# Output projection of a causal attention block in seven products over pairs of tiles, with the value weights split in quarters

**Profiler page.** The page is one execution under the profiler, slowest core; times in us unless marked ns, Lnnn a source line. Parts: engine busy times, 40 slices in busy tenths (PEclk is TensorE's granted clock), DMA queues, the critical chain, the costliest instruction groups (busy, mean ns, idle before and its releaser), DMA issues.

```text
span 1438.5 us, 31390 instructions; the slowest of 8 cores (1434.6 to 1438.5 us)
## 1 busy us (share of the span) xinstructions
PE 1413.9 (98%) x12652; PEld 1055.9 (73%) x12652; DVE 757.4 (53%) x1075; ACT 355.8 (25%) x472; POOL 70.8 (5%) x134
## 2 busy tenths in 40 slices
PE   5999999999999999999999999999999999999997
PEld 3887887766676778888646888746888745888743
DVE  6887664554444332756413666514665613575613
ACT  5553432311121111322201222201232301232201
POOL 0000000000000000100002000002000002000002
PEclk9999999999999999999999999999999999999999
DMA  9459864798766356955779555679555679655543
GB/s 272 155 126 287 248 174 137 169 284 218 221 168 170 95 173 193 267 153 155 209 221 295 155 154 153 197 214 306 164 155 153 183 223 293 182 155 152 148 131 117
DMA packets 82319, 274.28 MB, mean 191 GB/s; under 512 B 9345, under 2 KB 9601, under 8 KB 78466
## 3 DMA queue, kind: packets, MB, share of 16 engines
q1 hardware_dynamic: 65810, 195.46, 44.7%
q0 software_dynamic: 14496, 73.41, 19.5%
q10 hardware_dynamic: 1872, 3.41, 0.9%
HBM read 222.43 MB, written 68.68 MB: 202 GB/s over the span
## 4 chain that ended last, share of the span: by engine, by line
PE 95%; DVE 2%; issue 1%; ACT 1%; DMA 0%; DVEq 0%; POOLq 0%; ACTq 0%
PE ps L520 93%; PE ps L645 1%; PE ps L528 1%; ACT xt L1325 0%; DMA xt<-x 0%; DVE wql L870 0%; DVE xr L921 0%; DVE st L877 0%; DVE st L878 0%; ACT wqh L1308 0%; ACT qst L1307 0%; DVE qst L937 0%; ACT xr L1307 0%; DVE wvl L866 0%; DVE vspan L1021 0%
## 5 line engine op out<-in xcount | busy, mean ns | idle before, releaser
L520 PE MATMUL ps<-xs,ring 128*128 128x256 f16 x5376 | 587.5, 273 | 0.0
L520 PEld LDWEIGHTS ps<-xs,ring 128*128 128x128 f16 x5376 | 526.0, 98 | 61.7
L520 PE MATMUL ps<-ring,hA_hi 128*128 128x512 f16 x672 | 254.7, 379 | 0.0
L520 PE MATMUL ps<-ring,hA_lo 128*128 128x512 f16 x672 | 254.7, 379 | 0.0
L520 PE MATMUL ps<-xr,wqh 128*128 128x128 f16 x1728 | 147.0, 219 | 1.5 <-DVE q_s L956 1.5
L520 PE MATMUL ps<-xr,wql 128*128 128x128 f16 x864 | 145.8, 219 | 0.0
L520 PEld LDWEIGHTS ps<-xr,wqh 128*128 128x128 f16 x1728 | 133.5, 98 | 4.5 <-issue 1.6
L520 PEld LDWEIGHTS ps<-ring,hA_lo 128*128 128x128 f16 x672 | 65.8, 98 | 78.9
L520 PEld LDWEIGHTS ps<-ring,hA_hi 128*128 128x128 f16 x672 | 65.8, 98 | 78.8
L1307 ACT ACTIVATE hA_hi<-fh 128x1536 f16<-128x1536 f32 (+1 forms) x48 | 81.3, 1693 | 50.4 <-DVE fh L1181 50.4
L520 PE MATMUL ps<-pT_hi,v_hi 128*128 128x128 f16 x544 | 92.0, 219 | 0.8 <-issue 0.8
(11 more groups left out here) (165 smaller groups left out, 1535.2 us busy)
## 6 DMA issues: line engine op xcount, KB each, us to landing
ring<-wst_scr SPq DMA_DIRECT2D x252, 512.0 KB, 3.8
xs_scr<-xr POOLq DMA_DIRECT2D x8, 1792.0 KB, 8.1
xs<-xs_scr POOLq DMA_DIRECT2D x8, 1792.0 KB, 18.0
pb<-wprep POOLq DMA_DIRECT2D x13, 1024.0 KB, 10.6
wst_scr<-tb SPq DMA_DIRECT2D x52, 256.0 KB, 4.2
wst_scr<-pb SPq DMA_DIRECT2D x39, 256.0 KB, 3.6
xt<-x SPq DMA_DIRECT2D x16, 512.0 KB, 8.4
sscr<-stl SPq DMA_DIRECT2D x16, 512.0 KB, 4.5
```

Of the source, the lines that this page charges most:

```text
L520: return te.matmul(out, lhsT, rhs, start=start, stop=stop, skip_group_check=shared)
```

**Starting point.**

- time, median of 3 runs: 1439.53 us
- the profiled execution's own time: 1440.29 us
- span of its slowest core: 1438.5 us
- TensorE busy (PE): 1413.9 us, 98%
- VectorE busy (DVE): 757.4 us, 53%
- ScalarE busy (ACT): 355.8 us, 25%
- PE busy in 0 to 25 us: 10.58 us
- PE busy in 280 to 400 us: 120.00 us
- PE busy in 470 to 1400 us: 929.72 of 930 us
- PE busy from 1420 us to the end: 11.08 of 18.50 us
- DVE and ACT busy in 300 to 350 us: 22.88 and 9.19 us

**Reference program.**

```python
def _L0_attn_ref(x, w_qkv, w_out, b_out):
    scale = DIM_INNER ** (-0.5)            # DIM_INNER 512, x is (8, 2048, 1024)
    qkv = jnp.einsum('bnd,ed->bne', x, w_qkv)
    q, k, v = jnp.split(qkv, 3, axis=-1)
    sim = jnp.einsum('bid,bjd->bij', q, k) * scale
    ...
    sim = jnp.where(causal[None], sim, -jnp.finfo(sim.dtype).max)
    attn = jax.nn.softmax(sim, axis=-1)
    out = jnp.einsum('bij,bjd->bid', attn, v)
    return jnp.einsum('bnd,od->bno', out, w_out) + b_out
...
    gate = jnp.einsum('bsd,hd->bsh', x, wg)     # wg, wu, wd: int8-like weights / 127, hidden 3072
    up = jnp.einsum('bsd,hd->bsh', x, wu)
    h = jax.nn.silu(gate) * up
    return jnp.einsum('bsh,dh->bsd', h, wd)
...
    xn = _layernorm(x, axis=-1)
    s = _L0_attn_ref(xn, L0_attn_w_qkv, L0_attn_w_out, L0_attn_b_out)
    g = _silu(_L0_ffn_ref(xn, L0_ffn_w_gate, L0_ffn_w_up, L0_ffn_w_down))
    x = x + s * g
    return x
```

**Patch.** The output projection works on pairs of neighbouring tiles (rows of the even tile and of the odd tile as the two block rows), with seven products of 2 chunks x 3 matmuls instead of eight. The blocks of the output weights are loaded, summed and split into hi and lo for this. Because the two tiles of a pair now share products, each row of probabilities is multiplied by its reciprocal sum before the transposes, on ScalarE, and no longer when the projection is taken out of PSUM. Transposes use one PSUM bank instead of two, and values are interleaved with them by groups of four. The first product of the feed-forward part is issued inside the last pair's projection. The value weights come in three pieces (2, 2 and 4 chunks) and are rounded and split in four of two chunks instead of two of four; in the third pair two unit sums move behind the sum of product 7; the last block of the output is finished and stored in two halves, on the SyncE queue.

```diff
-SP = 16.0
-SG = 1.0 / 16.0
+SP = 8192.0
+SG = 16.0 / (SA * SP)
 SD = 64.0
 SH = 1.0 / 512.0
+KP = 1.0 / (16.0 * SD)
...
+PSTEPS = [1, 2, 6, 5, 7, 3, 4]
+WSTEPS = [5, 6, 7, 1, 2, 3, 4]
...
-    EARLY_SUMS = {(2, "b"): ((0, 0), (0, 1)), (2, "c"): ((0, 2), (0, 3)),
+    EARLY_SUMS = {(2, "b"): ((0, 0), (0, 1)), (2, "e"): ((0, 2), (0, 3)),
                   (3, "a"): ((1, 0), (1, 1)), (3, "b"): ((1, 2), (1, 3)),
                   (3, "c"): ((2, 0), (2, 1), (2, 2), (2, 3)),
                   (4, "b"): ((3, 0), (3, 1)), (4, "c"): ((3, 2), (3, 3)),
                   (5, "b"): ((4, 0), (4, 1)), (5, "c"): ((4, 2), (4, 3)),
-                  (7, "b"): ((5, 0), (5, 1), (5, 2), (5, 3))}
+                  (7, "d"): ((5, 0), (5, 1), (5, 2), (5, 3))}
...
+    def p_done(p, pr):
+        return on["pr_mm"], 7 * p + PSTEPS.index(pr) + 1
+
+    def p_bank(p, pr):
+        last = p == NP - 1
+        if pr in (1, 2):
+            return 4 if last else 7
+        if pr in (5, 3):
+            return 7
+        return 6 if last else 5
+
+    def pT_of(i):
+        return pT[i % 2] if i else pT_first
...
-        for h in range(2):
-            sy.dma_start(out=wvf[:, 4 * h:4 * h + 4], in_=wq_r[:, 4 * h:4 * h + 4, 1024:1536]).then_inc(on[f"dWv{h}"], 16)
+        for n, c in enumerate(WV_PIECES):
+            sy.dma_start(out=wvf[:, c], in_=wq_r[:, c, 1024:1536]).then_inc(on[f"dWv{n}"], 16)
...
+        last = len(all_blk) - 1
+        ti, hb = all_blk[last]
+        for half in range(2):
+            cs = slice(256 * half, 256 * half + 256)
+            sy.wait_ge(on["o_add"], last + 1 + half)
+            sy.dma_start(out=o_q[ti, hb][:, cs], in_=d_s1[1][:, cs]).then_inc(on["dEnd"], 16)
...
-            te.wait_ge(on["sm_exp"], i + 1)
-            before = turn_before(i, g)
-            if before is None and g:
-                te.wait_ge(on["x4q"], NP - 2)
-            elif before is None:
+            te.wait_ge(on["sm_nrm"], i + 1)
+            if i == 0:
                 te.wait_ge(on["v_lo"], 2 * NP)
             else:
-                te.wait_ge(on["p_lo"], before)
+                te.wait_ge(on["p_lo"], turn_no[i, g])
             pf = pf_first[i] if i < 2 else pfull[i % 2]
             for j in range(4 * g, min(4 * g + 4, i + 1)):
-                ins = te.transpose(bank(4 + g % 2)[:, (j - 4 * g) * 128:(j - 4 * g + 1) * 128], pf[:, j * 128:(j + 1) * 128], ident)
+                ins = te.transpose(bank(4)[:, (j - 4 * g) * 128:(j - 4 * g + 1) * 128], pf[:, j * 128:(j + 1) * 128], ident)
             ins.then_inc(on["tr_mm"], 1)
 
-        def values(i):
-            if i:
-                te.wait_ge(on["oa_lo"], i)
-            else:
+        def values(i, g):
+            if g == 0 and i:
+                te.wait_ge(on["oa_f"], i)
+            elif g == 0:
                 te.wait_ge(on["qk_lo"], 4 * NP - 3)
-            for j in range(i + 1):
-                if j % 4 == 0:
-                    te.wait_ge(on["p_lo"], turn_no[i, j // 4] + 1)
+            te.wait_ge(on["p_lo"], turn_no[i, g] + 1)
+            for j in range(4 * g, min(4 * g + 4, i + 1)):
                 for m in range(KQ):
                     o = bank(6)[:, m * 128:(m + 1) * 128]
                     ds = slice(m * 128, (m + 1) * 128)
-                    for q, (va, pa) in enumerate(three([vtk[0][:, j, ds], vtk[1][:, j, ds]], [pT[i % 2][0][:, j], pT[i % 2][1][:, j]])):
+                    for q, (va, pa) in enumerate(three([vtk[0][:, j, ds], vtk[1][:, j, ds]], [t[:, j] for t in pT_of(i)])):
                         ins = mm(o, va, pa, j == 0 and m == 0 and q == 0, j == i and q == 2, shared=True)
-            ins.then_inc(on["av_mm"], 1)
-
-        def project(i, n2):
-            cols = slice(n2 * 512, (n2 + 1) * 512)
-            te.wait_ge(on["oa_lo"], i + 1)
-            if i == 0 and n2 == 0:
-                te.wait_ge(on["wo_lo"], KQ)
-                te.wait_ge(on["x3q"], NP - 2)
-            elif i + 1 < NT:
-                te.wait_ge(on["pj_st"], 2 * i + n2)
+            if g == blocks(i) - 1:
+                ins.then_inc(on["av_mm"], 1)
+
+        def project(p, pr):
+            last = p == NP - 1
+            if pr == 1:
+                te.wait_ge(on["oe_lo"], p + 1)
+                if p == 0:
+                    te.wait_ge(on["x3q"], NP - 2)
+                elif last:
+                    te.wait_ge(on["p_lo"], len(turn_order))
+                else:
+                    te.wait_ge(on["x3q"], NP - 2 + p)
+            elif pr == 2:
+                te.wait_ge(on["s1q"], NP - 2 + p + 1)
+            elif pr == 6:
+                te.wait_ge(on["sum_lo"], NP + p + 1)
+                if p == 0:
+                    te.wait_ge(on["x4q"], NP - 2)
+                elif last:
+                    te.wait_ge(on["oa_f"], NT)
+                else:
+                    te.wait_ge(on["x4q"], NP - 2 + p)
+            elif pr == 5:
+                if last:
+                    te.wait_ge(on["x3q"], NP - 2 + p)
+                else:
+                    te.wait_ge(on["c11p"], p + 1)
+            elif pr == 7:
+                te.wait_ge(on["u2q"], NP - 2 + p + 1)
+            elif pr == 3:
+                te.wait_ge(on["s15q"], NP - 2 + p + 1)
             else:
-                te.wait_ge(on["p_lo"], len(turn_order))
-            oa = oaT[i % 2]
-            for kc in range(KQ):
-                for q, (a, w) in enumerate(three([oa[0][:, kc], oa[1][:, kc]], [wo[0][:, kc, cols], wo[1][:, kc, cols]])):
-                    ins = mm(bank(pj_bank(i, n2)), a, w, kc == 0 and q == 0, kc == KQ - 1 and q == 2)
-            ins.then_inc(on["pj_mm"], 1)
+                te.wait_ge(on["x7q"], NP - 2 + p + 1)
+            if p == 0:
+                te.wait_ge(on["wq_lo"], 8 + WSTEPS.index(pr) + 1)
+            for kc in range(2):
+                acts = [oaop[:, hl, LEFT[pr], kc * 128:(kc + 1) * 128] for hl in range(2)]
+                for q, (a, w) in enumerate(three(acts, [t[:, kc] for t in wo[pr]])):
+                    ins = mm(bank(p_bank(p, pr)), a, w, pr in (1, 6, 5) and kc == 0 and q == 0, kc == 1 and q == 2, shared=True)
+            ins.then_inc(on["pr_mm"], 1)
...
-        for i in range(NT):
-            if 0 < i and i + 1 < NT:
+        values(0, 0)
+        for i in range(1, NT):
+            p = i // 2 - 1
+            turn(i, 0)
+            if i + 1 < NT:
                 scores(i + 1)
-            if i:
-                for g in range(min(2, blocks(i))):
-                    turn(i, g)
-                project(i - 1, 0)
-                for g in range(2, blocks(i)):
-                    turn(i, g)
-            values(i)
-            if i:
-                project(i - 1, 1)
-        project(NT - 1, 0)
-        project(NT - 1, 1)
+            if blocks(i) > 1:
+                turn(i, 1)
+            if p >= 0:
+                for pr in ((5, 7) if i % 2 else (1,)):
+                    project(p, pr)
+            for g in range(blocks(i)):
+                values(i, g)
+                if g + 2 < blocks(i):
+                    turn(i, g + 2)
+            if p >= 0:
+                for pr in ((3, 4) if i % 2 else (2, 6)):
+                    project(p, pr)
+        project(NP - 1, 1)
+        product(0, 0, 0)
+        for pr in PSTEPS[1:]:
+            project(NP - 1, pr)
...
-            c = slice(4 * h, 4 * h + 4)
+            c = slice(2 * h, 2 * h + 2)
...
+            early_sums(z, "d")
+            if z == NP - 1:
+                wo_split(0)
             if z + 1 < NP:
                 sums_lo(z + 1)
             q_s15_sum(z)
+            if z == NP - 1:
+                wo_sum(2)
+                wo_sum(3)
             q_u2_sum(z)
+            if z == NP - 1:
+                wo_split(1)
+                wo_sum(4)
+                wo_split(2)
...
             q_x7(z)
+            early_sums(z, "e")
             q_lo(z, 1, q_s15)
             q_x3(z)
...
+            hi, lo = (t[:, gs] for t in pT_of(i))
+            ve.scalar_tensor_tensor(lo, src, SP, hi, ALU.mult, ALU.subtract).then_inc(on["p_lo"], 1)
+
+        def inv_row(i):
+            ve.wait_ge(on["sm_exp"], i + 1)
             if i >= 2:
-                ve.wait_ge(on[f"dS{i % 2}"], 16 * (i // 2))
-            elif i == 1:
-                ve.wait_ge(on["dQs0"], 16 * NP)
-                ve.wait_ge(on["dQs1"], 16 * NP)
-            ve.scalar_tensor_tensor(stl[i % 2][:, cols], bank(pj_bank(i, n2)), invr[i % 2], b_bc[:, cols],
-                                    ALU.mult, ALU.add).then_inc(on["pj_st"], 1)
-
-        def wo_split(kc):
-            ve.wait_ge(on["wo_hi"], kc + 1)
-            ve.scalar_tensor_tensor(wo[1][:, kc], wof[kc], SD, wo[0][:, kc], ALU.mult, ALU.subtract).then_inc(on["wo_lo"], 1)
-
+                ve.wait_ge(on["sm_nrm"], i - 1)
+            ve.reciprocal(invr[i % 2], rsum[i % 2]).then_inc(on["inv_r"], 1)
+
+        def even_lo(p):
+            ve.wait_ge(on["oe_hi"], p + 1)
```

(274 more changed lines are left out.)

176 lines of the change are left out of this document (92 added, 84 removed).

**Estimate beforehand.** The prediction took TensorE, busy for 1413.9 of 1438.5 us, to set the end. Its terms, -10.3 -1.8 -1.2 -0.8 +4 = -10.1 us, led from 1439.5 to about 1430 us, range 1424 to 1438.

**Effect.** Change in run time: +0.52%.

The changed kernel takes 1446.21 us (median of 6 runs; before, in the same comparison, 1439.10 us). The ratio is 1.0052, with a 95% interval of 1.0041 to 1.0064: about 7 us slower, where 9 us less was forecast. Some executions of both kernels have one die at a visibly lower clock; ratios, and the medians in the table further down, are of the other executions, and where a profiled execution shows such a die only the cores of the other die are read.

The account below looks back on a forecast made before the run.

Parts of the forecast that it names:

- The matmuls saved: Output projection: 336 instead of 384 matmuls of 512 columns, 0.215 us apart, give 10.3 us less.
- New gaps: Attention, tiles 1 to 4: normalising probabilities before the transposes makes TensorE wait, 4 us more; later tiles have enough work.
- The start: Value matmuls at the start: quarter pieces halve the weight split and the copy before it, about 1.8 us less.
- The third pair: Wait of 1.5 us for the sum after product 7: two unit sums ahead of it come later, about 1.2 us less.
- The end: Last output block: its four steps and its issue on another queue overlap in halves, about 0.8 us less.
- The rival named in the prediction: 15 tiles: single bank and in-order VectorE and ScalarE queues hold TensorE 1.2 us each, 18 us, about 1443; no separate chance.

**Why the prediction was wrong.**

It forecast about 9 us less (1430 us, 1424 to 1438), and the kernel became 7 us slower (ratio 1.0052, 1.0041 to 1.0064).

**The main cause of the measured outcome.** The seven-product projection puts waits on TensorE, which had hardly any: 16.0 us on the slowest core in the attention stretch, against 1.1 us before, and 5.8 us more because its clock dropped after them (0.83 of full speed from 280 to 300 us, down to 0.50 from 284 to 288 us; 0.91 from 340 to 360 us). These 20.7 us outweigh the 10.3 us of matmuls saved. The largest single item is the staging buffer of the projected rows. Two tiles are now finished as a pair, and their two 512 KB stores leave together and took 11.8 and 12.4 us at 338 us, where a single tile's store took 5.8 us before; the next pair needs the buffer within one tile, and TensorE waited 5.2 to 7.0 us for it on the eight cores. With a second pair of staging buffers, and nothing else changed, the time fell from ratio 1.0052 to 1.0013: 6 us of the 7, and of the 16 us between forecast and result. With another order of work in the first tiles on top, four of eight cores took 1430.4 to 1431.6 us, the forecast time, with 5.9 to 6.8 us of idle time left, while the other four, idle for 9.1 to 12.0 us, took 1435.9 to 1440.8 us. The Trainium skill (TensorE: Matmul & The Clock Gate, "What's actually happening") has a gate that sets TensorE's clock by how busy it has lately been; the trace agrees on the slowest core, at 0.50 behind two waits, while four other cores kept 1.00 behind nearly the same waits.

**The matmuls saved: right.** The sum took 48 matmuls at 0.215 us, 10.3 us. With two pairs of staging buffers the two cores with hardly any low clock (1.000 and 0.999) were busy for 1404.1 and 1403.6 us; the same cores before were busy for 1414.0 and 1412.9 us, 9.9 and 9.3 us more. The forecast let a product taken away count in full "unless new waits eat it". They did, so what failed is the price of the waits.

**New gaps, put at 4 us: the step that failed.** They were 14.9 us more idle time and 5.8 us of clock. The forecast had 4 us for tiles 1 to 4 and nothing for the later ones, which "have enough work between".
- For the first tiles it had the right place for the latency chains, and nearly the size. From 270 to 285 us TensorE waited 1.5 us for tile 0's scaling, 2.25 us for tile 1's split and 1.2 us for tile 2's scaling, 4.9 us in all.
- For the later tiles it had nothing, and they waited for more: 7.0 us for the staging buffer (0.9 us at 318, 3.75 us at 351 and 2.35 us at 556 us), 1.9 us for a split at 389 us and 1.7 us for a split at 533 us. It did not ask how long a finished pair may stay in its buffer. The trace of before had half of the answer: stores of these rows landed after 4.5 us in the median and 16.4 us at most, and nobody but GpSimd waited, because each of two buffers came up again only two tiles later. The change sends two stores at once, and each of them took longer there (11.3 to 12.4 us from 338 to 386 us on the slowest core; median of all its stores 5.7 us), and it shortens the time that they have.
- It gave the clock no term. The low clock cost 2.9 us from 280 to 300 us and as much again behind the waits at 351 and 556 us. After the gap of 3.75 us the first matmul took 0.58 us instead of 0.38, and the following ones started 0.43 us apart instead of 0.215.

**The start, put at 1.8 us: the mechanism was right, the size low.** The value matmuls began at 14.6 instead of 17.9 us, 3.3 us earlier, of which 2.6 us were left at the first scores.

**The third pair, put at 1.2 us: wrong.** The wait for the sum of product 7 was 1.5 us before and 1.9 us after. The unit sums that were moved did not release it. In the kernel before VectorE was itself idle ahead of the split that the sum follows, until ScalarE's copy came:

```profile
116.46 0.69 DVE L932 TENSOR_TENSOR qst<-ps,qst 128x512 f16<-128x512 f32 x1 [1.21 <-ACT qst L1307]
```

The chain of waits runs over ScalarE (start us, us, what):

```profile
114.65 1.23 ACT xt L1325
115.88 0.49 ACT qst L1307
...
117.07 0.69 DVE q_s L956
...
118.11 2.84 PE ps L520 x48
```

ScalarE normalises the next pair (1.23 us) ahead of the copy that VectorE's split, and then its sum, wait for. The forecast had read the releaser (VectorE's sum) and taken what stood before it in that engine's program for its cause, without following the chain one step further.

**The end, put at 0.8 us: low.** From the start of the last matmul to the end it took 7.8 us before and 5.5 us after, 2.3 us less. The start, the third pair and the end without the projection gave a ratio of 0.9980 (0.9968 to 0.9991), 2.9 us, against 3.8 us in the sum and 4.9 us in the two gains just named. Those were read on one core of one execution each; where the rest goes was not traced.

**The rival named in the prediction** was that in each of 15 tiles the single transpose bank and the in-order queues of VectorE and ScalarE hold TensorE for 1.2 us: 18 us of holds, 1443 us. It had the right side and nearly the sum, by another mechanism, so its number is in part luck. The trace has nine waits and not one in each tile, 7.0 of their 16.0 us are for the staging buffer, and only 1.7 us, at 533 us, are a wait of transposes for their bank.

**What the experiments did not bear out.** Storing the odd rows from another engine's queue left the ratio at 1.0048. Of the first four cores it freed two (wait 2.4 us) and not a third (5.8 us, store 13.3 us): both stores of a pair still left within 0.3 us of each other. The Trainium skill (DMA: Bandwidth & Descriptors, "Issuing engines are not separate DMA queues") says that transfers from all issuing engines end up on the same 16 DMA engines and interleave; the trace agrees, with stores of up to 14.6 us from the queue of their own. Another order of the first tiles alone took away waits of 4.9 us and put one of 3.6 us in their place (ratio 1.0045), because in-order queues had the first pair's sums ahead of the next tile's split.

**What stays open.** With two pairs of staging buffers and the first tiles mended, the fastest core took 1428.8 us (median over executions; 1434.5 before), but the slowest 1438.1 us, ratio 1.0006 (0.9994 to 1.0018). In the profiled execution the four slow cores wait for weight units: VectorE stood 6.4 to 7.9 us before a unit sum whose load came late (13.6 us on the slowest core), the next tile's reciprocal stood behind it in VectorE's queue, and so TensorE waited 3.5 to 5.0 us. None of the four fast cores has this wait. That this separates the cores was read from one execution; a kernel with the unit sums taken out of the middle of the tile was not tried. Two things more were not tried: sending the two stores of a pair apart in time, and how much of the low clock would stay at shorter gaps.

**What to carry to other kernels.**

When a change makes results come in larger groups, look at each buffer on their way out. What counts is how long the buffer may be held until its next writer, set against the time of its store when the whole group leaves at once: here the two stores that left together at 338 us took twice the time of the single one before, and a store that only GpSimd had waited for became the longest wait. A gain of matmuls on a full TensorE is worth its number only if each wait that the new order adds is priced, with the time at the lower clock that can follow it. And where eight cores share a metric, a mend has to hold on the slowest core: moving the store to another queue helped some cores and gave nothing.

**What the hardware showed beyond that.**

- The clock's drop is uneven for the same program. After about the same waits around 282 us, the granted clock from 262 to 290 us was 0.88 to 0.89 on cores 3, 5 and 7, 0.94 on core 6 and 1.00 on cores 0, 1, 2 and 4. Which cores are hit changes from execution to execution (core 3's mean clock was 0.994, 0.998, 1.000, 0.998 and 0.997 in five executions); the slowest of eight was 7 to 8 us behind the fastest, where before it was 2 to 4.
- The time of a 512 KB store from `stl` depends on what else is under way. In the kernel before it took 3.0 us between 410 and 479 us (DMA share 0.53 from 410 to 510 us) and 5.8 us at 338 us (share 0.95). In the changed kernel it took 12.4 us where the other tile's store had left half a microsecond earlier, and from a queue of its own up to 14.6 us.
